# A routed tower on one core: the tile's place kept in a register, the first batch chosen over three steps, the last batch routed ahead of the barrier

**Profiler page.** The page is one execution under the profiler, slowest core; times in us unless marked ns, Lnnn a source line. Parts: engine busy times, 40 slices in busy tenths (PEclk is TensorE's granted clock), DMA queues, the critical chain, the costliest instruction groups (busy, mean ns, idle before and its releaser), DMA issues. The chain is left out here.

```text
span 490.8 us, 12284 instructions
## 1 busy us (share of the span) xinstructions
PE 399.5 (81%) x3006; PEld 318.0 (65%) x3007; DVE 285.7 (58%) x1037; ACT 308.5 (63%) x1018; POOL 194.9 (40%) x378
## 2 busy tenths in 40 slices
PE   5878899999853288899999999979998750889883
PEld 4646676667542166677887887867786640778773
DVE  2345566566653345678778778777866525243342
ACT  1456576777741144788888888977887611566562
POOL 1414433433301213434644544536775335143333
PEclk9989899999975555999999999998999955699998
DMA  5567655565530793443453453301111111233231
GB/s 183 177 187 189 203 180 172 162 191 153 141 96 17 233 425 133 147 176 114 158 177 114 151 178 115 115 11 34 33 47 38 31 39 58 56 77 80 70 78 45
DMA packets 46727, 61.16 MB, mean 125 GB/s; under 512 B 23144, under 2 KB 39356, under 8 KB 45664
## 3 DMA queue, kind: packets, MB, share of 16 engines
q1 hardware_dynamic: 41392, 47.98, 31.7%
q10 hardware_dynamic: 2592, 7.08, 4.5%
q0 software_dynamic: 2704, 5.65, 3.9%
HBM read 43.70 MB, written 34.54 MB: 159 GB/s over the span
## 5 line engine op out<-in xcount | busy, mean ns | idle before, releaser
L514 ACT ACTIVATE ex<-s,less 128x64 f32<-128x64 f32 x144 | 36.3, 336 | 17.5 <-DVE less L678 16.4
L1053 ACT ACTIVATE ex<-bank,less 108x108 f32<-108x108 f32 x176 | 44.4, 359 | 0.5 <-DVE less L1321 0.5
L1416 POOL DMA_INDIRECT out<-res,to x25 | 24.0, 959 | 48.1 <-DVE res L1596 46.9
L850 POOL TENSOR_TENSOR rstd<-ve,pow_col 108x1 f32<-108x1 f32 x66 | 39.3, 595 | 5.2
L408 PE MATMUL bank<-w,patch 128*128 128x128 f32 x216 | 32.2, 306 | 8.8 <-DMA patch<-patches 6.3
L988 PE MATMUL bank<-v,pT 108*108 108x68 f32 x352 | 38.8, 265 | 0.4 <-ACT pT L1078 0.4
L1506 ACT ACTIVATE hT<-bank,first_w 128x128 f32<-128x128 f32 x100 | 28.5, 368 | 14.3 <-PE bank L1467 14.3
L988 PEld LDWEIGHTS bank<-v,pT 108*108 108x108 f32 x352 | 36.5, 181 | 1.2 <-ACT pT L1078 0.7
L408 PEld LDWEIGHTS bank<-w,patch 128*128 128x128 f32 x216 | 29.0, 214 | 9.6 <-DMA w<-weights 5.4
L672 DVE TENSOR_TENSOR s<-bank,bs 128x512 f32<-128x512 f32 x18 | 12.4, 691 | 38.4 <-DMA bs<-bd_dram 38.4
L847 POOL TENSOR_TENSOR ve<-mv,eps_ 108x1 f32<-108x1 f32 x66 | 12.9, 195 | 53.2 <-DVE mv L1202 53.2
(11 more groups left out here) (227 smaller groups left out, 1180.2 us busy)
## 6 DMA issues: line engine op xcount, KB each, us to landing
sorted_dram<-empty SPq DMA_DIRECT2D x16, 1217.4 KB, 6.0
bd_dram<-bd SPq DMA_DIRECT2D x18, 508.0 KB, 2.9
patch<-patches ACTq DMA_DIRECT2D x18, 384.0 KB, 3.3
bs<-bd_dram SPq DMA_DIRECT2D x36, 128.0 KB, 3.3
W_sb<-W SPq DMA_DIRECT2D x1, 2064.0 KB, 12.8
W_sb<-W SPq DMA_DIRECT2D x1, 2048.0 KB, 13.6
rest<-sorted_dram SPq DMA_DIRECT2D x25, 65.0 KB
nt<-sorted_dram SPq DMA_DIRECT2D x25, 64.0 KB, 1.9
```

What stands on the lines that cost most here:

```text
L514: e = nc.scalar.activation(ex[t.par][:, h * IMAGES:(h + 1) * IMAGES], s1[t.par][:, h, :], ACT.Exp, bias=less[t.par][:, h:h + 1])
L850: nc.gpsimd.tensor_tensor(rstd[t.par][:, :], ve[t.par][:, :], pow_col[0:G, :], ALU.pow)\
L1053: e = nc.scalar.activation(ex[t.par][:, h, :], S[0:G, h // HALF, (h % HALF) * G:(h % HALF + 1) * G], ACT.Exp, bias=less[t.par][:, h:h + 1])
L1416: pool.indirect_dma_start(out=out, out_offset=bass.IndirectOffsetOnAxis(ap=to[t.par][:, 0:1], axis=0), in_=res[t.par][:, :], in_offset=Non ...
```

**Old kernel.**

| what | before |
|---|---|
| time, median of 3 executions | 493.16 us (492.38 to 496.9) |
| profiled execution: time, span | 492.85 us, 490.8 us |
| TensorE matmul busy over the span | 399.5 us (81%) |
| VectorE, ScalarE, GpSimd busy | 285.7, 308.5, 194.9 us |
| second block ends | its last VectorE instruction starts at 402.85 us |
| SyncE lines 1432, 1433, 1438, 1439 on the chain that ended last | 8.3%, 6.7%, 8.0%, 6.2% of the span |

**Task.**

```python
    h = _layernorm(x + o, ln1_g, ln1_b)
    t = h.reshape(b * s, d)
    probs = jax.nn.softmax(t @ gate_W + gate_b, axis=-1)
    idx = jnp.argmax(probs, axis=-1)
    gw = jnp.max(probs, axis=-1)
    hid = jax.nn.gelu(jnp.einsum('nd,edf->enf', t, W1) + b1[:, None, :])
    out_all = jnp.einsum('enf,efd->end', hid, W2) + b2[:, None, :]
    onehot = jax.nn.one_hot(idx, E, dtype=t.dtype)
    out = jnp.einsum('ne,end->nd', onehot, out_all)
    out = out * gw[:, None]
    return out.reshape(b, s, d)
```

**Modification.** The place of a tile is loaded once into a register and handed over to a second register for the later load. The first batch has 10 groups; its steps of choice lie in three successive pipeline steps, and the row numbers are finished in a stage of their own at the end of a step. This order of `put` and `settle_rows` also holds for the second batch; its choice stays in one step. The last batch's routing and the tables of owners and places move from the third block to the end of the second, and so do the last sends. The loop of the second block covers two steps fewer.

```diff
...
-FIRST_END, SECOND_END = 11, 18
+FIRST_END, SECOND_END = 10, 18
...
-    LOOP = (5, 9)
-    BATCH_ENDS = {FIRST_END: (0, 0), SECOND_END: (1, FIRST_END)}
+    LOOP = (5, 8)
+    BATCHES = ((0, FIRST_END), (FIRST_END, SECOND_END), (SECOND_END, GROUPS))
+    CHOSEN_WITH = {FIRST_END - 1: 0, SECOND_END - 1: 1}
+    HOT_WITH = {FIRST_END: 0, SECOND_END - 1: 1}
+    SUMMED_WITH = {FIRST_END + 1: 0, SECOND_END - 1: 1}
+    PUT_WITH = {FIRST_END + 2: 0, SECOND_END: 1}
+    LASTG = TOKENS - (GROUPS - 1) * G
...
-                if not isinstance(t.n, int) or t.n <= FIRST_END:
+                if not isinstance(t.n, int) or t.n < FIRST_END + 3:
                     return
-                g = 2 * (t.n - FIRST_END - 1) + place
+                g = 2 * (t.n - FIRST_END - 3) + place
...
+        for g in range(FIRST_END + 4, SECOND_END):
+            send_row(g)
+        pool.wait_ge(s["slots_done1"], 3)
+        for q in kept:
+            pool.wait_ge(q, 16 * GROUPS // 2)
+        for g in range(SECOND_END, GROUPS):
+            send_row(g)
...
+        pe.wait_ge(s["hot_ready1"], 7)
+        rank_batch(nc, U0[0:G, 0:LAST_BATCH * EXPERTS], route, 2, SECOND_END, GROUPS).then_inc(s["ranks_done1"], 1)
+        pe.wait_ge(s["hot_ready1"], 8)
+        count = U0[0:G, LAST_BATCH * EXPERTS:(LAST_BATCH + 1) * EXPERTS]
+        for batch in range(3):
+            mm = nc.tensor.matmul(count, route["ones_b"][:, :], route["hot_sum_b"][:, batch, :], start=(batch == 0),
+                                  stop=(batch == 2))
+        mm.then_inc(s["ranks_done1"], 1)
...
+        act.wait_ge(s["less_found1"], 3)
+        nc.scalar.activation(route["expo"][:, SECOND_END:GROUPS, :], route["less"][:, SECOND_END:GROUPS, :], ACT.Exp)\
+          .then_inc(s["expo_done1"], 1)
+        act.wait_ge(s["expo_done1"], 3)
+        nc.scalar.activation(route["table_warm"][:, :], route["expo"][:, SECOND_END, 0:1], ACT.Gelu_apprx_tanh)
...
-        def choose(t):
-            if not isinstance(t.n, int) or t.n + 1 not in BATCH_ENDS:
-                return
-            b = t.n + 1
-            batch, a = BATCH_ENDS[b]
+        def tops(batch):
+            a, b = BATCHES[batch]
             shape = [G, b - a, EXPERTS]
-            r = {name: route[name][:, a:b] for name in ("top", "less", "cand", "first", "hotb")}
+            top, less = route["top"][:, a:b], route["less"][:, a:b, :]
             dve.wait_ge(s["logits_kept"], b)
-            chain(nc.vector.tensor_reduce(r["top"], lg_all[:, a:b, :], X, ALU.max))
-            nc.vector.tensor_tensor(r["less"], lg_all[:, a:b, :], over(r["top"], 2, EXPERTS, shape), ALU.subtract)\
+            chain(nc.vector.tensor_reduce(top, lg_all[:, a:b, :], X, ALU.max))
+            nc.vector.tensor_tensor(less, lg_all[:, a:b, :], over(top, 2, EXPERTS, shape), ALU.subtract)\
               .then_inc(s["less_found1"], 1)
+
+        def winners(batch):
+            a, b = BATCHES[batch]
+            shape = [G, b - a, EXPERTS]
+            first, cand = route["first"][:, a:b], route["cand"][:, a:b, :]
             dve.wait_ge(s["less_found1"], batch + 1)
-            chain(nc.vector.scalar_tensor_tensor(out=r["cand"], in0=r["less"], scalar=0.0,
+            chain(nc.vector.scalar_tensor_tensor(out=cand, in0=route["less"][:, a:b, :], scalar=0.0,
                                                  in1=over(V("rank_w", rows_=G), 1, b - a, shape), op0=ALU.is_ge,
                                                  op1=ALU.mult))
-            chain(nc.vector.tensor_reduce(r["first"], r["cand"], X, ALU.max))
-            nc.vector.tensor_tensor(r["hotb"], r["cand"], over(r["first"], 2, EXPERTS, shape), ALU.is_equal)\
-              .then_inc(s["hot_ready1"], 1)
+            chain(nc.vector.tensor_reduce(first, cand, X, ALU.max))
+            if b < GROUPS:
+                nc.vector.tensor_tensor(route["hotb"][:, a:b, :], cand, over(first, 2, EXPERTS, shape), ALU.is_equal)\
+                  .then_inc(s["hot_ready1"], 1)
+            else:
+                chain(nc.vector.tensor_tensor(route["hot"][:, :, :], cand, over(first, 2, EXPERTS, shape), ALU.is_equal))
+                nc.vector.tensor_tensor(route["hotb"][:, a:b, :], route["hot"][:, :, :],
+                                        over(V("valid", a, b, rows_=G), 2, EXPERTS, shape), ALU.mult)\
+                  .then_inc(s["hot_ready1"], 1)
+
+        def totals(batch):
+            a, b = BATCHES[batch]
             dve.wait_ge(s["hot_ready1"], 3 + 2 * batch)
-            chain(nc.vector.tensor_reduce(route["hot_sum"][:, batch, :], r["hotb"].rearrange("p g e -> p e g"), X, ALU.add))
+            chain(nc.vector.tensor_reduce(route["hot_sum"][:, batch, :], route["hotb"][:, a:b, :].rearrange("p g e -> p e g"),
+                                          X, ALU.add))
             nc.vector.tensor_copy(route["hot_sum_b"][:, batch, :], route["hot_sum"][:, batch, :])\
               .then_inc(s["hot_ready1"], 1)
 
-        def put(t):
-            if not isinstance(t.n, int) or t.n not in BATCH_ENDS:
-                return
-            batch, a = BATCH_ENDS[t.n]
-            b = t.n
+        def rows_of(batch, ranks):
+            a, b = BATCHES[batch]
+            chain(nc.vector.tensor_tensor(route["slot_h"][:, a:b, :], ranks.rearrange("p (g e) -> p g e", e=EXPERTS),
+                                          route["hotb"][:, a:b, :], ALU.mult))
+
+        def settle_rows(batch):
+            a, b = BATCHES[batch]
             dve.wait_ge(s["expo_done1"], batch + 1)
             chain(nc.vector.tensor_reduce(route["esum"][:, a:b], route["expo"][:, a:b, :], X, ALU.add))
             chain(nc.vector.reciprocal(sent[:, a:b, AT_WEIGHT], route["esum"][:, a:b]))
-            dve.wait_ge(s["ranks_done1"], batch + 1)
-            done(dve, "logits_done", t)
-            ranks = AT["logits"][0:G, EXPERTS:(b - a + 1) * EXPERTS].rearrange("p (g e) -> p g e", e=EXPERTS)
-            chain(nc.vector.tensor_tensor(route["slot_h"][:, a:b, :], ranks, route["hotb"][:, a:b, :], ALU.mult))
             chain(nc.vector.tensor_reduce(route["slot_f"][:, a:b], route["slot_h"][:, a:b, :], X, ALU.add))
             nc.vector.tensor_copy(route["slot"][:, a:b], route["slot_f"][:, a:b]).then_inc(s["slots_done1"], 1)
+
+        def part(work, at):
+            def stage(t):
+                if isinstance(t.n, int) and t.n in at:
+                    work(at[t.n])
+            return stage
+
+        def put(t):
+            if not isinstance(t.n, int) or t.n not in PUT_WITH:
+                return
+            a, b = BATCHES[PUT_WITH[t.n]]
+            dve.wait_ge(s["ranks_done1"], PUT_WITH[t.n] + 1)
+            done(dve, "logits_done", t)
+            rows_of(PUT_WITH[t.n], AT["logits"][0:G, EXPERTS:(b - a + 1) * EXPERTS])
...
-            (gate_maxima, 2), (third_residual, 3), (choose, 8)],
+            (gate_maxima, 2), (third_residual, 3), (part(settle_rows, PUT_WITH), 8), (part(tops, CHOSEN_WITH), 8),
+            (part(winners, HOT_WITH), 8), (part(totals, SUMMED_WITH), 8)],
...
+        tops(2)
+        winners(2)
+        totals(2)
+        dve.wait_ge(s["ranks_done1"], 4)
+        rows_of(2, U0[0:G, 0:LAST_BATCH * EXPERTS])
+        settle_rows(2)
...
-        sp.wait_ge(s["places_done"], 1)
-        sp.wait_ge(sorted_in, 16 * GROUPS)
-        def load(t):
-            reused(sp, "nT_done2", t)
-            at = sp.value_load(place[0:1, bass.ds(t.n, 1)], min_val=0, max_val=SLOTS // P - 1)
-            sp.dma_start(nt[t.par][:, :], in_tiles[bass.ds(at, 1), :, 0:P].rearrange("t p e -> (t p) e"))\
-              .then_inc(nt_in[t.par], 16)
-
-        def load_rest(t):
-            reused(sp, "res_done", t)
-            at = sp.value_load(place[0:1, bass.ds(t.n, 1)], min_val=0, max_val=SLOTS // P - 1)
-            sp.dma_start(rest[t.par][:, :], in_tiles[bass.ds(at, 1), :, P:ROW].rearrange("t p e -> (t p) e"))\
-              .then_inc(rest_in[t.par], 16)
-
-        pipeline(sp, [(load, 0), (load_rest, 3)], SLOT_TILES, *LOOP)
+        def tile_at(register, a, b):
+            at = sp.snap(register, min_val=0, max_val=SLOTS // P - 1)
+            return in_tiles[bass.ds(at, 1), :, a:b].rearrange("t p e -> (t p) e")
+
+        def read_place(t):
+            sp.reg_load(place_first[t.par], place[0:1, bass.ds(t.n, 1)])
+
+        def hand_over_place(t):
+            sp.reg_mov(place_last[t.par], place_first[t.par])
+
+        def load(t):
+            if isinstance(t.n, int) and t.n == 0:
+                sp.wait_ge(sorted_in, 16 * GROUPS)
+            reused(sp, "nT_done2", t)
+            sp.dma_start(nt[t.par][:, :], tile_at(place_first[t.par], 0, P)).then_inc(nt_in[t.par], 16)
+
+        def load_rest(t):
+            reused(sp, "res_done", t)
+            sp.dma_start(rest[t.par][:, :], tile_at(place_last[t.par], P, ROW)).then_inc(rest_in[t.par], 16)
+
+        pipeline(sp, [(hand_over_place, 2), (read_place, 0), (load, 0), (load_rest, 3)], SLOT_TILES, *LOOP)
...
```

(125 more changed lines are left out.)

**Effect.** Faster: a run takes 2.4% less time than it did.

The changed kernel takes 481.18 us (median; 481.13 to 481.85) against 492.91 us for the kernel before, a ratio of 0.9758 (0.9719 to 0.9797): 11.7 us less, inside the range forecast. The profiled execution took 481.16 us with a span of 479.4 us. One row of the table before needs a correction: the shares of SyncE's four lines given there are of the stretch from 360 us to the end, not of the span; of the span lines 1432, 1433, 1438 and 1439 are 2.2%, 1.8%, 2.1% and 1.6%.

A forecast was written before the change was run, and what follows sets the result against it. The prediction took SyncE's reads and issues to bound the expert stage, with TensorE next. Its terms, 4 (experts), 3 (first batch and clock), 1.5 (second batch) and 2.5 (border), took 11 us off 493.2: 482.5 us, range 477 to 489.5.

The forecast's parts named there:

- The bound: Expert stage: SyncE's own reads and issues set 2.60 us per tile; with one read the pace falls to TensorE's.
- The term of 4 us: Expert stage: pace falls to about 2.35 us over some 19 tiles, 4 to 5 us less, taken as 4.
- the floor: Expert stage: TensorE's busy time, 2.28 us per tile at full clock, about 2.35 us with its gaps.
- The cost of the reads: Expert stage: two reads per tile, some 0.45 us each; with one, SyncE should need about 2.15 us.
- The second block's 4.5 us: Second block: 2 us from the first batch, 1 us from the clock and 1.5 us from the second batch.
- 2 us to the first batch: Second block: parts of the choice fit in their steps' slack, row numbers move behind the logits' eviction; 2 us less.
- 1.5 us to the second batch: Second block: TensorE's stop of 2.49 us shrinks, as the eviction no longer waits for ScalarE's exponentials; 1.5 us less.
- The clock term: Second block, after the first batch's stops: milder stops give back some of the clock's sag, 1 us.
- The border's 2.5 us: Between second block and experts: routing ahead of the barrier hides the last send's landing; 2.5 of 4.0 us saved.
- The rival: Four routing steps still stop TensorE about 1.5 us, clock drops, expert pitch stays 2.6 us: about 499 us; slower, chance 0.04.

The follow-up runs named there:

- border put back: Changed kernel with the last batch's routing, the tables and the last sends back at the start of the third block, register kept: 482.72 us, ratio 0.9802.

**Why the prediction was right, and which of its terms were not.**

The main cause of the 11.7 us is the register in the expert stage. Put alone into the kernel before, it made it take 480.75 us instead of 491.94 (ratio 0.9793, 0.9748 to 0.9838); the whole change gave 0.9758. Without the register the rest of the change gave a ratio of 0.9922 (0.9879 to 0.9966), while the median of all its twelve executions, 493.66 us, lies above the 491.86 us of the kernel before: the rest is worth about 1% at most, and perhaps nothing. The forecast of 482.5 us was right in its sum and in where the bound lay. Its shares were wrong: the expert stage gave more than its term, the rest less, and that the two errors cancelled was luck.

**The bound was named rightly.** The forecast said that SyncE's own reads and issues paced the expert stage, two tiles in 5.20 us with no wait in between, and that the pace would fall to TensorE's. It did: tiles follow each other at 2.09 us in the changed kernel and at 2.05 us with the register alone, and the chain there is matmul after matmul.

**The term of 4 us for it was too small.** With the register alone the expert stage, from the first turned tile to the end, shrank by 11.1 us, in the changed kernel by 7.9 us. The step that failed is the floor: the forecast took TensorE's busy time, 26.55 us for 198 instructions or 2.28 us per tile, as the least that a tile can take, and 2.35 us with gaps. But in that stretch TensorE stood idle for 3.45 of 30 us, and its eight matmuls of a layer were recorded with 1.06 to 1.16 us. Early in the stage of the kernel before, where TensorE did not wait, the records overlap (start, duration, engine, line, operation):

```profile
425.22 0.27 PE L1460 MATMUL bank<-w,nt 128*128 128x128 f32 x1
425.33 1.06 PE L1467 MATMUL bank<-t2T,first_w 128*128 128x128 f32 x8
426.23 1.06 PE L1482 MATMUL bank<-W_sb,hT 128*128 x8
427.12 0.27 PE L1460 MATMUL bank<-w,nt 128*128 128x128 f32 x1
```

The second layer begins 0.90 us after the first, whose record lasts 1.06 us, and the next tile 1.90 us after this one. So the trace before already showed tiles at 1.90 us. With the register alone 248 instructions fitted into 30 us, and most tiles took 1.90 us or 2.2 us in turn. The forecast's own stretch also held a better number: weight loads were busy 23.29 us for 196, so 17 of a tile take 2.02 us, and the pace became 2.05. The Trainium skill, "Perfetto Trace Analysis", section "Identifying the Most-Contended Engine", says that the share of busy matmul time is no good measure of how near TensorE is to its limit, and recommends the busy share of the weight loads as one of two better ones. This case's traces agree: 2.02 us was nearer to the 2.05 us measured than 2.28 us.

**The cost of the reads was also mis-sized.** The forecast counted two reads of about 0.45 us and one saved, which left SyncE 2.15 us per tile. Each read came with two register operations and a bounds test, 0.71 us from read to issue; plain register loads took 0.46 us. With registers but still two plain reads per tile the kernel took 485.18 us (ratio 0.986), and its tiles followed each other at 2.19 us, against 2.60 before and 2.05 with one read. So in this order the plainer form gave more than the read left out. That is not the whole price of a read: in the changed kernel SyncE waited 4.1 us in 30, 0.29 us per tile, so by an estimate it needs 2.09 less 0.29, some 1.80 us per tile. The second plain read then costs it about 0.39 us, most of which is hidden because TensorE sets the pace. Whether one read in the old form, with its bounds test, would have been enough was not measured.

**The second block's 4.5 us were too much.** The forecast gave 2 us to the first batch, 1 us to the clock and 1.5 us to the second batch. The block went from 238.63 to 236.53 us, but the same old code took 237.69 and 240.74 us in two other kernels and the same new code 235.53 and 239.22. Measured between logits evictions, around each batch (us):

| kernel | 9th to 16th (first batch) | 16th to last (second batch) |
|---|---|---|
| before | 67.50 | 34.41 |
| before, with the register alone | 66.32 | 34.80 |
| before, register and two plain reads | 66.30 | 34.73 |
| changed | 66.95 | 33.17 |
| changed, without the register | 66.75 | 33.00 |
| changed, border put back | 70.01 | 32.49 |
| changed, first sends a step later | 63.80 | 32.91 |

The second batch gave 1.2 to 2.3 us, near the 1.5 forecast. The first batch gave nothing: 66.75 and 66.95 us stand against 66.3 us for the old code in the two traces without a drop of the clock. Here the step that failed is that the row numbers could move behind the logits' eviction without a price. The stops that the forecast named did shrink (1.49 us at the choice to none, 1.56 to 0.23 at the eviction, 2.49 to 0.68 at the second batch). But GpSimd enters its step ahead of the others and stands in front of the first send until the row numbers are settled, and the next normalization lies behind that send. It did so in the kernel before, too (in the bracket the idle time before the send):

```profile
332.62 1.13 POOL L877 DMA_INDIRECT sorted_dram<-sent,slot  x1 [3.88 <-issue]
```

With the row numbers behind the eviction they came later, the wait grew to 4.42 us, TensorE stopped for 1.45 us for that normalization, and the step took 12.42 us. With the first batch's sends started one step later the step took 9.27 us and the seven steps 63.80 us, so the gain that the forecast had expected here lay in that order. That this kernel's time of 479.08 us is lower than the changed kernel's is not shown, since the intervals overlap.

**The clock term could not be counted on.** The forecast added 1 us because the clock sagged after the first batch's stops. In the trace before it was 0.77 from 330 to 335 us, and the step behind the stops took 10.35 us. In two other kernels with the same code and the same two stops (1.49 and 1.55 to 1.56 us) it stayed at 1.00, and that step took 9.24 us. So the term had the size of the sag in that one trace, but the sag does not come each time. In the changed kernel the clock fell after the new stop of 1.45 us, and with the border put back, where the same stop stands, it was at its lower level of 1.2 GHz for a whole stretch. The clock is the last number but two, first in the changed kernel and then with the border put back:

```profile
340.00:345.00 5.00, 3.55 (x17) 2.42 (x14) 2.91 (x9) 1.87 (x6) 4.28 (x7) 0.80 0.21 63
```

```profile
350.00:355.00 5.00, 5.00 (x28) 4.78 (x28) 1.93 (x7) 3.50 (x13) 2.88 (x6) 0.50 0.08 25
```

There the seven steps took 70.01 us. With the sends a step later there is no such stop, and the clock stayed at 1.00.

**The border's 2.5 us were 1.3 us at most.** The way from the last eviction to the first turned tile went from 15.87 to 15.07 us. Over all kernels traced it took 15.47 to 16.36 us with the old border and 15.07 to 15.47 us with the new one, 0.6 us less in the mean. The forecast hid the landing of the last send behind the barrier. But the barrier begins with a drain of GpSimd's queue, and that ended at 411.1 us, 2.2 us after the last send's record and 3 us after VectorE was ready; clearing and the second half of the barrier came on top, and SyncE's first load was issued at 413.31 us. In the kernel before GpSimd's last send ahead of the barrier ended some 6 us before VectorE was ready, and VectorE waited 1.86 us for the barrier.

**The rival did not come.** The forecast's way to a slower kernel had every step with routing work stop TensorE by 1.5 us and SyncE's place taken by another wait. Only one step did, and no other wait took the place.

What stays open: the expert stage is 3.3 us longer in the changed kernel than with the register alone, with the same program for its tiles. Those between 427 and 437 us follow each other at 2.4 us instead of 2.05. At the end GpSimd waits 2.95 us in front of the last scatter but one, where it waits 0.81 us with the register alone. A wait of 1.78 to 3.09 us stands there in all four kernels with the new second block, and one of 0.81 to 1.18 us in the three with the old one. Since one of the four has the old border, the border alone does not cause it; what does was not found.

**What to carry to other kernels.**

When an engine that only issues transfers is the whole chain, count its register instructions, not its transfers: read a value once, in the plainest form, and keep it. Take the floor of the next bound from a stretch in which that engine is fed: here tiles at 1.90 us in the kernel before, and the weight loads per tile (2.02 us), came nearer to the 2.05 us measured than the matmul time of the starved stretch (2.28). Before work is moved in front of a barrier, ask what the barrier itself waits for. Before a stage is split over steps, ask which queue runs ahead and stands in front of its result.

**What the runs showed of the hardware.**

A barrier behind indirect DMAs of GpSimd waited for its queue to drain until 2.2 us after the last send's record (2.5 us in a run that sent one row ahead of the barrier and the last seven behind it), and until 1.3 us after a plain operation (400.70 to 402.02 us in the kernel before). Whether the drain waits for the landing was not tested. A read of a register from SBUF took SyncE mostly 0.27 us, in single cases up to 0.48 us, and the instructions around it could cost as much again: 0.71 us from read to issue with them, 0.46 us without. Stops of TensorE of about 1.5 us were followed by a lower granted clock in one of three traces of the old code (0.77) and not in the other two (1.00), and in all three traces of the new code that have the stop (0.80, 0.80, and 0.89 then 0.50).
